# The second LayerNorm on ScalarE, v spread in groups of three, and another order of the five engine queues

**Profiler page.** One profiled execution on the slowest core, in us unless ns is written; L12 is line 12 of the kernel. 1 busy time (PEld: TensorE's weight loads), 2 busy tenths in 40 slices (PEclk: granted clock), 3 DMA queues, 4 the chain that ended last, 5 costly groups with the idle time before them and its releaser, 6 DMA issues.

```text
span 387.6 us, 6865 instructions
## 1 busy us (share of the span) xinstructions
PE 324.3 (84%) x1902; PEld 222.0 (57%) x1902; DVE 268.6 (69%) x704; ACT 235.2 (61%) x427; POOL 220.5 (57%) x219
## 2 busy tenths in 40 slices
PE   0997699997999898777985808699999999999970
PEld 0752132332333333314454607599999999999970
DVE  2643699996988798887344698156566877777671
ACT  1547878885879576531333310287888888888840
POOL 3102499999999999989433021777403742333331
PEclk9999899998999899987568755599999999999995
DMA  4892941000010101101002200456401310000000
GB/s 132 228 258 5 78 105 32 27 3 28 0 29 17 37 3 55 42 14 54 27 0 84 37 3 0 118 160 165 123 3 29 92 42 30 30 23 27 24 29 14
DMA packets 28882, 21.36 MB, mean 55 GB/s; under 512 B 7063, under 2 KB 25902, under 8 KB 28846
## 3 DMA queue, kind: packets, MB, share of 16 engines
q1 hardware_dynamic: 25728, 12.39, 14.4%
q0 software_dynamic: 3072, 8.52, 7.8%
q10 hardware_dynamic: 46, 0.01, 0.0%
HBM read 14.50 MB, written 8.52 MB: 59 GB/s over the span
## 4 chain that ended last, share of the span: by engine, by line
PE 24%; issue 13%; POOL 10%; DVE 8%; DMA 1%; ACT 1%; POOLq 0%; DVEq 0%; ACTq 0%
PE psum L1514 11%; POOL out_dram L451 6%; POOL xn L397 2%; PE psum L1525 2%; PE psum L1526 2%; PE psum L1373 2%; DVE in_slot L1150 2%; POOL qkv_j L382 1%; PE psum L1400 1%; DVE kvsum L904 1%; PE psum L1332 1%; PE psum L1340 1%; DMA blk<-token_rows,token_of 1%; PE psum L1495 1%; PE psum L1384 1%
## 5 line engine op out<-in xcount | busy, mean ns | idle before, releaser
L1514 PE MATMUL psum<-x_all,w_now 128*128 x728 | 98.2, 279 | 0.8 <-DVE x_all L1174 0.8
L1514 PEld LDWEIGHTS psum<-x_all,w_now 128*128 128x128 f32 x728 | 90.5, 195 | 1.2 <-issue 1.1
L904 DVE TENSOR_TENSOR_SCAN kvsum<-rho,psum 128x512 f32<-128x512 f32 x64 | 76.2, 1207 | 16.4 <-POOL qkv_j L382 13.4
L382 POOL TENSOR_TENSOR qkv_j<-kvsum,qk_k 128x512 f32<-128x512 f32 x64 | 84.3, 1339 | 2.5 <-DVE kvsum L904 1.3
L728 ACT ACTIVATE w_now<-w_both 128x768 f32 x91 | 76.0, 836 | 12.0 <-DVE table L1160 11.9
L451 POOL DMA_INDIRECT out_dram<-blk,token_of x32 | 31.1, 973 | 65.9 <-DVE blk L1184 65.0
L1207 DVE TENSOR_TENSOR hid<-act_h,psum 128x256 f32<-128x256 f32 x91 | 38.1, 419 | 25.8 <-ACT act_h L750 24.9
L750 ACT ACTIVATE act_h<-psum 128x256 f32<-128x256 f32 x91 | 34.9, 383 | 27.6 <-PE psum L1514 27.5
L1323 PE MATMUL psum<-vT,selv 32*128 32x512 f32 x128 | 37.0, 653 | 7.4 <-DVE kvsum L904 5.1
L440 POOL DMA_INDIRECT blk<-token_rows,token_of x32 | 30.9, 966 | 18.8 <-issue 9.4
L1168 DVE SCALAR_TENSOR_TENSOR blk<-psum,blk 128x128 f32 x91 | 28.5, 313 | 15.4 <-issue 11.2
(11 more groups left out here) (219 smaller groups left out, 579.2 us busy)
## 6 DMA issues: line engine op xcount, KB each, us to landing
w_nat<-in_L_ffn_w_dram SPq DMA_DIRECT2D x8, 256.0 KB, 4.2
token_rows<-gb_rows SPq DMA_DIRECT2D x8, 256.0 KB, 12.3
token_rows<-x_all SPq DMA_DIRECT2D x8, 256.0 KB, 2.4
token_rows<-h_row SPq DMA_DIRECT2D x8, 256.0 KB, 3.4
w_nat<-in_L_ffn_w_dram SPq DMA_DIRECT2D x8, 128.0 KB, 4.6
x_all<-in_L_attn_x_dram SPq DMA_DIRECT2D x1, 512.0 KB, 3.9
blk<-token_rows,token_of POOLq DMA_INDIRECT x32, 3.2
out_dram<-blk,token_of POOLq DMA_INDIRECT x32, 2.2
```

Of the source, the lines that this page charges most:

```text
L382: pool.tensor_tensor(qkv_j[j][:, :], kvsum[g % NK][:, :], qk_k[n % 2][:, :], ALU.mult)\
L904: dve.tensor_tensor_scan(kvsum[g % NK][:, :], rho[n % 2][:, :], rep_bank(n, j), 0.0, ALU.mult, ALU.add).then_inc(s["kvsum_done"], 1)
L1514: last = pe.matmul(bank[i % 3][:, c_ * 128:(c_ + 1) * 128], w_now[i % NW][:, c_ * 128:(c_ + 1) * 128], x_flat[:, bass.ds(xs[i], 128)], sta ...
```

**Starting point.**

| what | value |
|---|---|
| median of 3 runs | 387.19 us (386.97 to 387.49) |
| the profiled execution's own time | 389.43 us |
| span of the profiled execution | 387.6 us |
| PE busy | 324.3 us (84%) |
| DVE busy | 268.6 us (69%) |
| ACT busy | 235.2 us (61%) |
| POOL busy | 220.5 us (57%) |

**Task.**

```python
mod = (silu(c) @ wmod).reshape(8, 6, 1, 128)          # sa, ca, ga, sb, cb, gb per batch
h = layernorm(x) * (1 + ca) + sa
# attention(h): x_norm = layernorm(h)*ln_g + ln_b;  q, k, v = x_norm @ W_qkv + b_qkv
#   gate = sigmoid(h @ W_gate + b_gate);  gate /= mean(gate) + EPS
#   q, k = relu(q*gate)**2 + EPS, relu(k*gate)**2 + EPS
#   over time t, per head: kv += k_t (outer) v_t;  ks += k_t
#       out_t = (q_t @ kv) / (q_t . ks + EPS)
#   return out @ W_proj + b_proj
x = x + ga * attention(h)
h = layernorm(x) * (1 + cb) + sb                       # "x2" and "h2" in the kernel
# experts(h): scores = h @ gate_w.T; top 2 of 8, softmax over the two
#   y = sum over the two of prob * (silu(h @ w1.T) * (h @ w2.T)) @ w3.T
x = x + gb * experts(h)
```

**Modification.**

`normalise_x2` moves from GpSimd (subtract, multiply) to ScalarE (scale and bias), for which VectorE forms the bias in a new operation, `shift_x2_of`. v is spread by three groups (3, 3 and 2 columns) in place of four pairs. The eight scans of a batch, their spread copies and most of what lies beside them come in another order on all engines; PSUM banks are shared in another way; the routing groups are of 20 and 12 tiles in place of 24 and 8; in the drain the expert weights are transposed after the last scores, in place of between the steps of the last batches.

```diff
-    GROUPS = ((0, 6 * NT), (6 * NT, 8 * NT))
+    GROUPS = ((0, 5 * NT), (5 * NT, 8 * NT))
...
-        y_bank, m_bank, q_bank, k_bank, x_bank = bank[3], bank[4], bank[5], bank[6], bank[7]
+        y_bank = bank[3]
+        k_bank, t2_bank = bank[4], bank[4]
+        xt_bank, c_bank, v_bank, den_bank, row_bank = bank[5], bank[5], bank[5], bank[5], bank[5]
+        z_bank, var_bank, q_bank, score_bank = bank[6], bank[6], bank[6], bank[6]
+        gm_bank, x_bank = bank[7], bank[7]
-        unit_bank = [m_bank if u < 4 or u % 2 else x_bank for u in range(UNITS)]
+        unit_bank = [bank[4 + u % 4] for u in range(UNITS)]
... GpSimd
-            for b in range(-2, B):
+            for b in range(-1, B):
+                q_times_ksum(b - 1)
+                times_q(b - 1, 3)
+                times_q(b - 1, 4)
...
+                times_q(b - 1, 7)
+                x_hat(b + 1)
                 gate_of(b + 1)
                 q_times_k(b)
                 times_q(b, 0)
                 times_q(b, 1)
-                normalise_x2(b - 2)
                 times_q(b, 2)
-                q_times_ksum(b)
-                times_q(b, 3)
...
-                x_hat(b + 2)
-                times_q(b, 6)
-                times_q(b, 7)
-            normalise_x2(B - 2)
-            normalise_x2(B - 1)
... ScalarE
+            def normalise_x2(n):
+                if here(n):
+                    wait(act, "x2shift_done", n + 1)
+                    wait(act, "x2xnT_p", n)
+                    for t in range(NT):
+                        last = act.activation(xn2[:, t, :], x_all[:, n * NT + t, :], ACT.Identity,
+                                              bias=shift_x2[:, t:t + 1], scale=rstd_x2[:, t:t + 1])
+                    last.then_inc(s["x2xn_done"], 1)
...
             for b in range(-3, B):
+                square_k(b)
+                sigmoid(b + 1)
+                ln_of_k(b)
+                k_of(b)
+                rough_inverse_k(b)
+                modulate(b + 2)
...
+                ln_of_var(b + 1)
+                rstd_of_var(b + 1)
+                normalise_x2(b - 3)
+                row_of_h2(b - 4)
+                ln_of_gm(b + 1)
+                relu_q(b)
+                ln_of_den(b - 1)
+                inverse_den(b - 1)
+                inverse_gm(b + 1)
+                square_q(b)
+                q_of(b)
+                ln_of_x2(b - 2)
+                scale_of_x2(b - 2)
+                h2_of(b - 3)
+                x_normal(b + 3)
+                square(b + 2)
+                exp_of_z(b + 2)
+                softplus(b + 2)
+                relu_k(b + 1)
+                take_v(b + 1)
... VectorE
+            def shift_x2_of(n):
+                if here(n):
+                    wait(dve, "x2rstd_done", n + 1)
+                    wait(dve, "x2xn_done", n)
+                    dve.scalar_tensor_tensor(shift_x2[:, :], meanvar[:, :, 0], -1.0, rstd_x2[:, :], ALU.mult, ALU.mult)\
+                        .then_inc(s["x2shift_done"], 1)
...
             for b in range(-1, B):
+                newton_b(b)
+                stats_of_x2(b - 2)
                 ratio_of_k(b)
+                mean_of_x2(b - 2)
                 prefix(b, 0)
+                copy_scores(b - 4)
                 prefix(b, 1)
-                stats_of_x2(b - 2)
-                gated_q(b + 1)
-                mean_of_x2(b - 2)
                 prefix(b, 2)
                 sum_of_k(b)
+                gated_k(b + 1)
                 divide(b - 1)
                 prefix(b, 3)
-                gated_k(b + 1)
+                gated_q(b + 1)
                 prefix(b, 4)
+                shift_x2_of(b - 2)
+                prefix(b, 5)
+                newton_a(b + 1)
                 add_x(b - 1)
-                prefix(b, 5)
                 prefix(b, 6)
-                copy_scores(b - 3)
                 prefix(b, 7)
-                newton_a(b + 1)
-                newton_b(b + 1)
... TensorE
-            def replicate(n, pr):
+            def replicate(n, group):
                 if here(n):
+                    columns = range(3 * group, min(3 * group + 3, DH))
                     wait(pe, "v_done", n + 1)
-                    wait(pe, "kvsum_done", n * DH + 2 * pr - 1)
-                    for j in (2 * pr, 2 * pr + 1):
+                    wait(pe, "kvsum_done", n * DH + columns[-1] - 2)
+                    for j in columns:
... the loop of TensorE
+            for b in range(-2, B):
+                head_sums(b - 2, 1)
+                z_of(b + 1)
...
+                k_raw(b)
+                replicate(b - 1, 1)
+                v_raw(b)
+                q_raw(b)
+                x_transposes(b + 2)
...
+                project(b - 2)
+                variance(b + 1)
+                replicate(b - 1, 2)
+                rows_of_h2(b - 4)
+                head_sums(b - 1, 0)
+                gate_mean(b + 1)
+                scores(b - 4)
+                denominator(b - 1)
+                replicate(b, 0)
+                bias_of(b - 1)
                 centred(b + 2)
+                x2_transposes(b - 3)
... TensorE, the drain
             x2_transposes(B - 3)
-            prepare(0)
+            rows_of_h2(B - 3)
+            head_sums(B - 1, 1)
             scores(B - 3)
-            prepare(1)
-            rows_of_h2(B - 3)
-            prepare(2)
-            head_sums(B - 1, 1)
-            prepare(3)
+            project(B - 1)
             x2_transposes(B - 2)
...
             scores(B - 1)
             rows_of_h2(B - 1)
-            for u in range(8, UNITS):
+            count_pairs(0)
+            for u in range(4):
                 prepare(u)
-            count_pairs(0)
             count_pairs(1)
+            for u in range(4, UNITS):
+                prepare(u)
```

More of the change, by code:

```diff
@@ L358, in gate_of @@
                     wait(pool, "tk_done", n)
+                    wait(pool, "tq_done", n)
                     pool.tensor_tensor(gate[:, :], sg[:, :], inv_gm[:, :], ALU.mult).then_inc(s["gate_done"], 1)
@@ L389, in x_hat @@
                     wait(pool, "v_p", n)
+                    wait(pool, "k_p", n)
+                    wait(pool, "q_p", n)
                     pool.tensor_tensor(xh[:, :], hT[n % 2][:, :], rstd2[:, :], ALU.mult).then_inc(s["xh_done"], 1)
[L392 to L399, removed]
-            for b in range(-2, B):
+            for b in range(-1, B):
+                q_times_ksum(b - 1)
+                times_q(b - 1, 3)
+                times_q(b - 1, 4)
+                times_q(b - 1, 5)
+                times_q(b - 1, 6)
+                times_q(b - 1, 7)
+                x_hat(b + 1)
                 gate_of(b + 1)
@@ L494, in modulate @@
                     wait(act, "z_p", n - 1)
-                    act.activation(hT[n % 2][:, :], x_bank, ACT.Identity, bias=column(mod[:, SA, :], n),
+                    wait(act, "centre_p", n - 1)
+                    act.activation(hT[n % 2][:, :], xt_bank, ACT.Identity, bias=column(mod[:, SA, :], n),
                                    scale=column(mod[:, CA, :], n)).then_inc(s["hT_done"], 1)
@@ L551, in take_v @@
                     wait(act, "v_p", n + 1)
-                    wait(act, "vrep_p", 4 * (n - 1))
-                    act.activation(vT[n % 2][:, :], m_bank, ACT.Identity, bias=bias_qkv[:, 2:3]).then_inc(s["v_done"], 1)
+                    wait(act, "vrep_p", 3 * (n - 1))
+                    act.activation(vT[n % 2][:, :], v_bank, ACT.Identity, bias=bias_qkv[:, 2:3]).then_inc(s["v_done"], 1)
             def relu_k(n):
@@ L557, in relu_k @@
                     wait(act, "k_done", n)
+                    wait(act, "lnk_done", n)
                     wait(act, "tk_done", n + 1)
@@ L599, in q_of @@
                     wait(act, "qk_done", n)
+                    wait(act, "qkk_done", n)
                     act.activation(qT[:, :], uq[:, :], ACT.Identity, bias=eps_col[:, :]).then_inc(s["q_done"], 1)
@@ L900, in prefix @@
                     g = n * DH + j
-                    wait(dve, "vrep_p", 4 * n + j // 2 + 1)
+                    wait(dve, "vrep_p", 3 * n + j // 3 + 1)
                     wait(dve, "rho_done", n + 1)
@@ L930, in mean_of_x2 @@
                     wait(dve, "x2stats_done", n + 1)
-                    wait(dve, "x2xn_done", n)
+                    wait(dve, "x2shift_done", n)
                     for t in range(NT):
@@ L1070, in _ @@
             mean_of_x2(B - 1)
+            copy_scores(B - 3)
+            route(0, 10, 13)
+            shift_x2_of(B - 1)
+            route(0, 13, 19)
             copy_scores(B - 2)
-            route(0, 10, LINKS)
+            route(0, 19, LINKS)
             copy_scores(B - 1)
@@ L1075, in _ @@
             route(1, 6, 10)
-            route(1, 10, LINKS)
+            route(1, 10, 13)
+            route(1, 13, 19)
+            route(1, 19, LINKS)
             def step(n):
@@ L1241, in set_up @@
                 pe.wait_ge(s["wsetup"], 13)
```

(94 more changed lines are left out.)

143 lines of the change are left out of this document (55 added, 88 removed).

**Outcome.** Change in run time: -4.5%.

The kernel takes 369.79 us after the change (368.7 to 375.48 in four runs) against 387.16 us before; the ratio is 0.9549, with a 95% interval of 0.9521 to 0.9576.

A forecast was written before the change was run, and what follows sets the result against it. GpSimd was taken to bound the attention, with VectorE next. Five batches 7.7 us, the last batch 2 and the drain 9, less 1 for filling the pipeline, leave about 18 us: 369 us, range 359 to 381.

The forecast's parts named there:

- GpSimd's queue: Attention: GpSimd, busy 39.04 of 40 us, sets the pace; moving the x2 normalisation takes out 3.13 us a batch, leaving 15.6.
- the five batches: Attention, third to eighth batch: a batch falls from 18.73 to 17.2 us, giving 7.7 us back.
- VectorE as the next limit: Attention after the move: VectorE, at 16.1 us a batch, becomes the limit; ScalarE holds 14.6 and is not.
- The last batch and the drain: End of attention and after: about 2 us from the last batch, 9 us net from late weights and shorter normalisations.
- the filling of the pipeline: Start of the attention: filling the pipeline in the new order costs one us more.
- The other side: Attention: five uses of one PSUM bank a step stretch a batch beyond 18.73 us; at 21, about 396 us; slower 0.11.

The follow-up runs named there:

- the second trace of the changed kernel: The changed kernel profiled once more with no edit: 368.63 us, span 366.9, against 375.48 us in its first profiled execution.

**Why the prediction was right, and where it was not.**

The forecast was 369 us, by a normalisation that leaves GpSimd's queue and a drain with fewer waits; the kernel takes 369.79. The sum held because two errors in it cancelled: by the traces the five batches of steady attention gave 4.2 us more than forecast, and the first two batches lost 3.8 us more. That the total fits so closely is luck.

**The main cause: GpSimd's queue, right.** The forecast read GpSimd, busy for 39.04 of 40 us, as the engine that set the pace of the attention. Moving the x2 normalisation alone to ScalarE, in the old order, brings the kernel from 388.02 to 375.38 us, some 12.6 of the 17.4 us of the whole change, and takes VectorE's wait for GpSimd's products over five batches from 11.2 to 1.3 us. Putting it alone back on GpSimd in the new order brings 396.66 us. TensorE's clock is not the cause: in the kernel before a batch took 18.95 and 18.97 us where the granted clock was 1.00, the full speed, and 19.06 and 19.07 us where it was 0.91 on average.

**The five batches, right in direction and sized too small.** The forecast took 17.2 us a batch and 7.7 us in all; the traces show 16.35 us and 11.9 us. With the normalisation alone moved a batch is 17.54 us, so the rest of the change takes another 1.2 us off each: 0.7 us in the three middle batches, which have a clock of 1.00 in both, and more in the first and the last, where the clock was 0.91 and 0.90 with the normalisation alone and 1.00 in the changed kernel. It does so only once GpSimd has room: with the normalisation back on GpSimd, a batch of the new order takes 19.47 us, more than the 18.73 before, and 18.79 us in the one batch of five that kept a clock of 1.00. What the order of the queues gives and what v in groups of three gives was not separated.

**VectorE as the next limit, right for two batches of five.** The forecast divided VectorE's busy time by the batches, found 16.1 us and named it the next limit, and in the changed kernel it is indeed busy for 98.5% of the five batches. With its prefix sum of k left out, the first two of them fall from 16.97 and 17.21 to 16.06 and 16.29 us, less than half of the 2.2 us that the sum took there; the next two stay (16.67 and 16.66, 16.13 and 16.30 us), and VectorE waits for TensorE instead. The kernel took 367.09 us, which the noise does not tell from 369.79. What sets the other batches was not tried. In the third of the five TensorE is busy for 16.40 and ScalarE for 16.23 of 16.67 us, so these two, and the handovers between them, are the candidates; the forecast had ruled ScalarE out with 14.6 us, a mean over a longer stretch.

**The last batch and the drain, right in size, wrong in reason.** Forecast were 2 us and 9 us; in the second trace of the changed kernel the last batch falls from 16.47 to 13.39 us and the drain behind it from 34.09 to 24.20 us. The step that failed is that the last division waits 10.5 us "since TensorE has expert weights to transpose in between", so that moving them takes most of that wait away and some of it returns behind the pair counts. Of that wait the three units of weights make 3.3 us; in the rest TensorE, busy for 10.53 of the 10.55 us, works off what the attention had left it, at a clock of 0.50. With the drain alone rewritten the kernel takes 388.40 us, the same as before.

What the traces show in its place has two parts. Ahead of the division, the changed kernel waits 5.41 us in an execution in which TensorE had its full clock again, and 9.65 us in another with the same instructions, in which it still had 0.50. So 4.2 of the 9.9 us of the drain hang on the clock, and at the same clock the wait became shorter by 0.9 us only. Why the clock came back some 10 us sooner in one execution than in the other is not shown. Behind the division, up to the pair scan, the drain goes from 23.54 to 18.79 us. With the normalisation alone moved to ScalarE it is 19.32 us, so this part, 4.8 us where the forecast had some 3, is mostly the normalisation's (the mean clocks were 0.83, 0.82 and 0.91). What the smaller first routing group gives was not separated. And nothing returned behind the pair counts: from the pair scan to the table it is 21.56 us before and 21.57 us after. So the 9 us came out by luck.

**The first two batches, missed.** The forecast had one microsecond for the filling of the pipeline. The change also puts the member tables of the routing from ahead of the first batch to behind its scans; the first two batches take 38.01 in place of 33.20 us, and with the tables alone put back they take 32.80 us and the kernel 361.06 us. The prediction did not price this line of the diff. Of that gain the trace shows 5.2 us in the first two batches and 1.3 in the next; 3.1 more lie in the last batch, which had a clock of 1.00 there, and the drain. Two of the four runs, with a lower mean clock, took 363.3 and 363.4 us.

**The other side.** The forecast named, for the slower outcome, one PSUM bank with five uses in a step, stretching a batch beyond 18.73 us. A batch of the new order is that long, 19.47 us, only with the normalisation on GpSimd, and there the trace shows TensorE waiting for products (2.58 us in one batch). The bank was not tried by itself.

**What to carry to other kernels.**

An engine that is busy for 97% of a steady stretch is worth relieving, and the gain of a move is bounded by what is next in line. A busy share near one is not yet a proof of the limit: take work away from that engine alone, and compare batch by batch, at the same clock. Here that gave 0.9 us where VectorE had no gap, nothing where it had one, and the mean of the five batches hid both.

Before a wait is put down to the code, compare TensorE's granted clock in it: the same wait in the same kernel took 5.41 us at 1.00 and 9.65 us at 0.50.

An order of the queues is good or bad for a given load of each engine. The one here, with the old load, brings the kernel from 388.02 to 396.66 us; with the new load the kernel goes from 375.38 to 369.79 us. By the traces 4.8 us of the loss, which the changed kernel bears too, come from the small member tables and not from the order of the loop. So when a diff moves calls about, price every one of them, also the small one-time tables that land between two steps of a full loop.

**What the runs showed of the hardware.**

VectorE instructions with two inputs in SBUF can become long beside a GpSimd that is at work. The six multiplications of the member tables take 0.79 us in all when GpSimd is idle and 5.00 us when it runs one operation after another. In the attention, with GpSimd at work each time, the prefix sum of k takes between 1.19 and 2.17 us and the shift of x2, four numbers a partition, between 0.14 and 0.72 us. Where the sum is short, GpSimd pays: beside one of 1.19 us its three products took 4.79 us, and three products elsewhere in the same trace 3.72 us. The scans that read one input from PSUM stay at about 1.20 us throughout. The Trainium skill, on the page "SBUF — State Buffer", section "Who interferes with whom", states that a VectorE instruction with two SBUF inputs contends with a GpSimd instruction that reads SBUF; these traces agree, with the numbers just given.

TensorE's granted clock sets the length of its fp32 work: the eight matmuls of the sum over the heads took 1.94 us at a granted clock of 0.50 (1.2 GHz) and 1.07 us at 1.00 (2.4 GHz), in two executions of the changed kernel.
